# A four-layer graph network: joint products, small steps on GpSimd, another order

## What was changed

There are four parts. In `ORDER` the tokens `b_t.1.*` and `b_t.3.*` (and their `b_tout`) are gone, so that `b_t.0` covers groups 0 and 1, and `b_t.2` groups 2 and 3, in products of 512 columns. The scaling of the probabilities goes from VectorE to GpSimd (`b_p1`, `b_p2`), while the reciprocal of the sums stays on VectorE under a token of its own (`b_r1`, `b_r2`). Newton's step goes to GpSimd (`b_root`, `c_root`), except for the last group of the last layer, where VectorE does it for its graph on a single column; that group's `c_olo` goes the other way, from GpSimd to VectorE. And the whole of `ORDER` is another sequence. The list is shown by its entries of `b_t` and the end alone:

```diff
 ORDER = """
...
-    b_t.0.1@2 ... b_t.0.0@1 b_y.0.1@0 ... b_S.0.0@0 b_t.1.0@3 ... b_t.1.1@3 ... b_t.2.0@1 b_t.2.1@3 ... b_t.3.1@2 ... b_t.3.0@1
+    b_y.0.0@1 ... b_y.0.1@2 ... b_t.0.1@3 ... b_t.0.0@2 ... b_y.1.1@3 b_S.0.0@2 ... b_S.1.0@2 ... b_t.2.0@2 b_t.2.1@0 ... b_S.2.0@0
...
-    c_ohi.3.1 c_olo.3.1 c_norm.2.0 c_stats.3.0 c_O.3.1@0 c_guess.3.0 c_centre.3.0 c_stats.3.1 c_guess.3.1 c_zn.3.0
-    c_centre.3.1 c_zn.3.1 c_gain.2.0""".split()
+    c_root.2.0 c_stats.3.0 c_guess.3.1 c_norm.2.0 c_centre.3.0 c_zn.3.1 c_gain.2.0 c_guess.3.0 c_zn.3.0""".split()
```

```diff
@@ -363,6 +363,19 @@
                 ins.then_inc(pool_chain, 1)
                 gate.wait_ge(pool_chain, links[0])
 
+            def newton(k, q, graphs):
+
+                part = slice(graphs[0], graphs[-1] + 1)
+                link(start(eng.tensor_scalar(rsquare[k][q][:, part, 0], mv[k][q][:, part, 1], LN_EPS, -0.5, ALU.add, ALU.mult)))
+                guess, square, root = (lambda g, t=t: t[k][q][:, g, 0:1] for t in (rguess, rsquare, rstd))
+                gate.wait_ge(*end_of("b_guess" if k == "1" else "c_guess", q))
+                for g in graphs:
+                    ins = start(eng.tensor_scalar(square(g), guess(g), guess(g), square(g), ALU.mult, ALU.mult))
+                link(ins)
+                for g in graphs:
+                    ins = start(eng.tensor_scalar(root(g), square(g), 1.5, guess(g), ALU.add, ALU.mult))
+                return ins
+
             link(eng.memset(ident[:, :], 0.0))
             start(eng.affine_select(out=ident[:, :], in_=ident[:, :], compare_op=ALU.not_equal, fill=1.0,
                                     base=0, pattern=[[-1, P]], channel_multiplier=1)).then_inc(ident_made, 1)
@@ -427,6 +440,23 @@
                         ins = start(eng.tensor_scalar(xT[q][:, c], xT[q][:, c], b3o_all[:, c:c + 1], 1.0, ALU.add,
                                                       ALU.mult))
                     ins.then_inc(done[kind], 1)
+                elif kind in ("b_p1", "b_p2"):
+                    k = kind[-1]
+                    gate.wait_ge(*end_of(f"b_r{k}", q))
+                    for g in range(G):
+                        ins = start(eng.tensor_scalar(prob[q][:, g, :], prob[q][:, g, :], rtotal[k][q][:, g:g + 1], 1.0,
+                                                      ALU.mult, ALU.mult))
+                    ins.then_inc(done[kind], 1)
+                elif kind == "b_root":
+                    gate.wait_ge(*end_of("b_stats", q))
+                    newton("1", q, range(G)).then_inc(done[kind], 1)
+                elif kind == "c_root":
+                    gate.wait_ge(*end_of("c_stats", q, n))
+                    link(newton("3", q, range(G)))
+                    for g in range(G):
+                        ins = start(eng.tensor_scalar(shift[q][:, g:g + 1], mv["3"][q][:, g, 0:1], rstd["3"][q][:, g, 0:1], -1.0,
+                                                      ALU.mult, ALU.mult))
+                    ins.then_inc(done[kind], 1)
                 elif kind == "c_gain":
                     gate.wait_ge(*end_of("c_norm", q, n))
                     gate.wait_ge(spread_loaded, 16)
@@ -434,7 +464,7 @@
                     link(start(eng.tensor_tensor(row[q][:, :, :], row[q][:, :, :], across("g3"), ALU.mult)))
                     start(eng.tensor_tensor(row[q][:, :, :], row[q][:, :, :], across("be3"), ALU.add))\
                         .then_inc(done[kind], 1)
-                elif kind == "c_olo":
+                elif kind == "c_olo" and q < LAST:
                     gate.wait_ge(*end_of("c_ohi", q, n))
                     start(eng.tensor_tensor(loT[q][:, :, n, :], out_of("C", q, n), hiT[q][:, :, n, :].bitcast(fp32), ALU.subtract))\
                         .then_inc(done[kind], 1)
@@ -551,7 +581,7 @@
                     gate.wait_ge(*end_of("b_RT", q))
                     start(act(probT[q][:, :, :], by_graph(ps_of["b_RT", q, 0]), ACT.Copy)).then_inc(done[kind], 1)
                 elif kind == "c_norm":
-                    gate.wait_ge(*end_of("c_zn", q, n))
+                    gate.wait_ge(*end_of("c_root", q, n))
                     for at, g in enumerate(graphs_of(q, n)):
                         ins = start(act(row[q][:, g, :], ps_of["c_O", q, n][:, at * D:(at + 1) * D], ACT.Identity,
                                         scale=rstd["3"][q][:, g, 0:1], bias=shift[q][:, g:g + 1]))
@@ -570,6 +600,16 @@
                 links[0] += 1
                 ins.then_inc(dve_chain, 1)
                 gate.wait_ge(dve_chain, links[0])
+
+            def newton(k, q, part):
+
+                guess, square, root = (t[k][q][:, part, 0] for t in (rguess, rsquare, rstd))
+                link(start(eng.scalar_tensor_tensor(out=square, in0=guess, scalar=-0.5, in1=guess, op0=ALU.mult,
+                                                    op1=ALU.mult)))
+                link(start(eng.scalar_tensor_tensor(out=square, in0=mv[k][q][:, part, 1], scalar=LN_EPS, in1=square,
+                                                    op0=ALU.add, op1=ALU.mult)))
+                return start(eng.scalar_tensor_tensor(out=root, in0=square, scalar=1.5, in1=guess, op0=ALU.add,
+                                                      op1=ALU.mult))
 
             for w in W1c_split:
                 eng.memset(w[:, :, D + 1:D + 2].bitcast(fp32), 0.0)
@@ -603,6 +643,10 @@
                     at = lambda name: columns[:, COLUMNS.index(name) * C:(COLUMNS.index(name) + 1) * C]
                     start(eng.tensor_scalar_mul(b0k_scaled[:, :], at("b0k"), SCALE0)).then_inc(const_made, 1)
                     eng.tensor_scalar_mul(b3k_scaled[:, :], at("b3k"), SCALE0).then_inc(const_made, 1)
+                elif kind == "c_olo" and q == LAST:
+                    gate.wait_ge(*end_of("c_ohi", q, n))
+                    start(eng.tensor_tensor(loT[q][:, :, n, :], out_of("C", q, n), hiT[q][:, :, n, :].bitcast(fp32), ALU.subtract))\
+                        .then_inc(done[kind], 1)
                 elif kind in ("A_max", "C_max"):
                     gate.wait_ge(*end_of(f"{kind[0]}_score", q, 0))
                     gate.wait_ge(*end_of(f"{kind[0]}_score", q, 1))
@@ -659,14 +703,10 @@
                     link(ins)
                     start(eng.reduce_max(nm["1"][q][:, :], prob[q][:, :, :], axis=AX.X, negate=True))\
                         .then_inc(done[kind], 1)
-                elif kind in ("b_p1", "b_p2"):
+                elif kind in ("b_r1", "b_r2"):
                     k = kind[-1]
                     gate.wait_ge(*end_of(f"b_exp{k}", q))
-                    link(start(eng.reciprocal(rtotal[k][q][:, :], total[k][q][:, :])))
-                    for g in range(G):
-                        ins = start(eng.tensor_scalar(prob[q][:, g, :], prob[q][:, g, :], rtotal[k][q][:, g:g + 1], 1.0,
-                                                      ALU.mult, ALU.mult))
-                    ins.then_inc(done[kind], 1)
+                    start(eng.reciprocal(rtotal[k][q][:, :], total[k][q][:, :])).then_inc(done[kind], 1)
                 elif kind == "b_ptout":
                     gate.wait_ge(adjT_loaded[q], 16)
                     gate.wait_ge(*end_of("b_PT", q))
@@ -683,37 +723,23 @@
                     for g in graphs:
                         ins = start(eng.bn_aggr(mv[k][q][:, g, :], stats[k][q][:, g, :]))
                     ins.then_inc(done[kind], 1)
-                elif kind in ("b_zn", "c_zn"):
-                    k = "1" if kind[0] == "b" else "3"
-                    part, graphs = (slice(0, G), range(G)) if k == "1" else (span(q, n), graphs_of(q, n))
-                    gate.wait_ge(*end_of("b_guess" if k == "1" else "c_guess", q, n))
-                    guess, square, root = (lambda g, t=t: t[k][q][:, g, 0:1] for t in (rguess, rsquare, rstd))
-                    for g in graphs:
-                        ins = start(eng.tensor_scalar(square(g), guess(g), guess(g), -0.5, ALU.mult, ALU.mult))
-                    link(ins)
-                    for g in graphs:
-                        ins = start(eng.tensor_scalar(square(g), mv[k][q][:, g, 1:2], LN_EPS, square(g), ALU.add, ALU.mult))
-                    link(ins)
-                    for g in graphs:
-                        ins = start(eng.tensor_scalar(root(g), square(g), 1.5, guess(g), ALU.add, ALU.mult))
-                    link(ins)
-                    if k == "1":
-                        for at, g in enumerate(graphs):
-                            ins = start(eng.tensor_scalar(row[q][:, g, :], ps_of["b_ctx", q, n][:, at * D:(at + 1) * D],
-                                                          mv["1"][q][:, g, 0:1], rstd["1"][q][:, g, 0:1], ALU.subtract,
-                                                          ALU.mult))
-                    elif q < LAST:
-                        for g in graphs:
-                            ins = start(eng.tensor_scalar(shift[q][:, g:g + 1], mv["3"][q][:, g, 0:1], root(g), -1.0,
```

(61 more changed lines are left out.)

21 lines of the change are left out of this document (added).

## What the kernel has to compute

```python
x = _L0_gnn_ref(x, adj, ...)   # 8 heads, bias a_i + c_j + log(adj + 1e-9), plus x
# second layer
q = node_fts @ Wq + bq
k = node_fts @ Wk + bk
scores = jnp.where(mask, -1e+18, jnp.einsum('bod,bid->boi', q, k) / denom)
attn = jnp.where(mask, 0.0, jax.nn.softmax(scores, axis=2))
x = node_fts + jnp.einsum('boi,bie->boe', attn, node_fts) @ Wc
out = (x - mu) * jax.lax.rsqrt(var + 1e-05) * gamma + beta
# third layer: single head, logits q_i + k_j, leaky relu, softmax, plus feats
masked = logits + (1.0 - adj_mat) * NEG_INF
masked = jnp.where(masked >= 0, masked, LEAKY_SLOPE * masked)
out = jnp.einsum('bnm,bmh->bnh', jax.nn.softmax(masked, axis=-1), feat_proj)
# fourth layer: 8 heads, log(clip(adj, 1e-8)), output projection
return _layer_norm(x + out @ Wo.T + bo, gamma, beta)
```

## Baseline

| | before |
|---|---|
| time, median of 3 runs | 145.3 us (144.81 to 145.94) |
| profiled execution | 144.88 us, span 143.0 us on its slowest core |
| TensorE (PE) busy | 130.9 us (92%), 1468 matmuls |
| VectorE (DVE) busy | 111.0 us (78%), 305 instructions |
| ScalarE (ACT) busy | 103.9 us (73%), 342 instructions |
| GpSimd (POOL) busy | 71.3 us (50%), 108 instructions |
| chain that ended last | PE 73%, DVE 19%, issue 3%, ACT 2% |
| `loT` of the fourth layer's output on POOL (L439) | 734 ns each, 8 of them |
| `loT` of group 0 on DVE (L599), the same shape | 416 ns each |
| scaling of probabilities on DVE (L667), in `w0k` and in `w0q` | 322 and 532 ns each, 8 each |
| matmuls of 256 columns in a row, around 15.5 us | a pair starts each 0.24 us |

### Profiler output for the unedited kernel

How to read it: one execution, slowest core, us unless ns; L and a number is a source line. 1 busy time by engine, 2 the same in 40 slices (tenths; PEclk the granted TensorE clock), 3 DMA queues, 4 the chain that set the end, 5 groups by cost and what they waited for, 6 DMA issues and landing times.

```text
span 143.0 us, 3943 instructions; the slowest of 8 cores (141.5 to 143.0 us)
## 1 busy us (share of the span) xinstructions
PE 130.9 (92%) x1468; PEld 116.6 (82%) x1468; DVE 111.0 (78%) x305; ACT 103.9 (73%) x342; POOL 71.3 (50%) x108
## 2 busy tenths in 40 slices
...
DMA packets 4050, 7.60 MB, mean 53 GB/s; under 512 B 576, under 2 KB 1856, under 8 KB 3904
## 3 DMA queue, kind: packets, MB, share of 16 engines
...
q10 hardware_dynamic: 144, 0.02, 0.1%
...
## 4 chain that ended last, share of the span: by engine, by line
PE 73%; DVE 19%; issue 3%; ACT 2%; POOL 0%; DVEq 0%; POOLq 0%
PE psum L792 59%; PE psum L795 13%; DVE stats L681 3%; DVE pT L622 2%; DVE w0q L667 2%; DVE inverseT L640 1%; DVE rsquare L695 1%; DVE rstd L698 1%; DVE row L702 1%; DVE rsquare L692 1%; DVE turned L636 1%; DVE mv L684 1%; DVE outT L648 1%; DVE row L713 1%; DVE inverse L639 1%
## 5 line engine op out<-in xcount | busy, mean ns | idle before, releaser
L514 ACT ACTIVATE expS<-psum,negmax 128x128 f32<-128x128 f32 x128 | 36.3, 408 | 3.3 <-DVE negmax L609 2.8
L374 POOL TENSOR_TENSOR loT<-xT,hiT 128x256 fp32r<-128x256 f32 x22 | 16.2, 744 | 24.4 <-ACT hiT L465 24.2
L609 DVE TENSOR_REDUCE negmax<-psum 128x4 f32<-128x512 f32 x32 | 20.6, 682 | 6.7 <-PE psum L792 6.6
L622 DVE SCALAR_TENSOR_TENSOR pT<-adjT,psum 128x512 f32<-128x512 f32 x32 | 21.2, 678 | 3.6 <-PE psum L795 3.3
L795 PE MATMUL psum<-ident,expS 128*128 128x128 f32 x128 | 18.9, 276 | 0.0
L795 PEld LDWEIGHTS psum<-ident,expS 128*128 128x128 f32 x128 | 14.5, 140 | 1.7 <-ACT expS L514 0.6
L439 POOL TENSOR_TENSOR loT<-outT,hiT 128x256 fp32r<-128x256 f32 x8 | 5.7, 734 | 19.4 <-ACT hiT L561 19.2
L465 ACT ACTIVATE hiT<-xT 128x256 fp32r<-128x256 f32 x24 | 9.9, 424 | 2.8 <-DMA xT<-xT_in 2.3
L792 PE MATMUL psum<-kT,qT 32*128 32x128 f32 x256 | 9.4, 283 | 0.0
L792 PEld LDWEIGHTS psum<-kT,qT 32*128 32x128 f32 x256 | 7.9, 186 | 1.3 <-issue 1.0
L792 PE MATMUL psum<-pT,picks 128*32 128x256 f32 (+1 forms) x144 | 8.6, 361 | 0.0
...
## 6 DMA issues: line engine op xcount, KB each, us to landing
...
w<-w_in SPq DMA_DIRECT2D x1, 1024.0 KB, 12.9
...
```

Of the source, the lines that this page charges most:

```text
L374: start(eng.tensor_tensor(loT[q][:, n], xT[q][:, n], hiT[q][:, n].bitcast(fp32), ALU.subtract))\
L514: last = start(act(expS[:, t % EXPS, m, :], tiles[:, n, m // G, m % G, :], ACT.Exp, bias=negmax[:, n, m:m + 1]))
L609: start(eng.reduce_max(negmax[:, n, :], tiles[:, n].rearrange("p c g j -> p (c g) j"), axis=AX.X, negate=True)).then_inc(done[kind], 1)
L622: start(eng.scalar_tensor_tensor(out=pT[:, t % OUTS].rearrange("p c g i -> p c (g i)"), in0=merged(adjT[q][:, :, :]), scalar=least, in1=ps ...
```

## On the chip

New time over old: 1.013, so slower.

The changed kernel is slower, by 1.3%. Two of its executions took 146.86 and 146.96 us, against a median of 144.81 us for five executions of the kernel before (144.68 to 145.94): a ratio of 1.013, 95% interval 1.0066 to 1.0195. Executions in which cores stand at a clearly lower granted clock, or which are over 1.5% above the fastest of their kernel, are left out of every comparison; here these are three of the changed kernel's five, with cores at 0.82 and 159.75 to 160.81 us. The profiled execution took 146.96 us, with a span of 145.3 us on its slowest core.

The account below looks back on a forecast made before the run. The prediction took TensorE to bound the kernel nearly everywhere, busy 130.9 of 143.0 us. Its terms, -0.2 -1.3 -0.3, made -1.8 us, from 145.3 to 143.5 us, with 141.0 to 146.0 as the range.

Parts of the forecast that it names:

- joint products: Products of 512 columns remove 24 matmuls and as many weight loads, not columns; TensorE gains about 0.2 us.
- less idle time in the middle: In 50-80 us, a shorter VectorE queue gives back 1.3 us of the 2.5 us idle on TensorE.
- the last group's lo part on VectorE: At the end, it takes 0.42 instead of 0.73 us on VectorE, which gives 0.3 us.
- the new list: The new order of the whole kernel, put at no gain by itself.
- The way named to the other side: Eight 0.4 us waits for a second engine's queue eat the gain; joint product delays first scores: 147.0 us; slower by over 1%: 0.14.

## Looking back

### Why the prediction was wrong

The forecast was 1.8 us faster than 145.3 us, by three terms (joint products 0.2 us, less idle time in the middle 1.3 us, the last group's lo part on VectorE 0.3 us), with the new list counted as nothing, and Newton's step for the last group, rewritten on VectorE, counted without any wait. The measured ratio was 1.013, some 2 us slower.

**Main cause.** Two things whose cost the forecast had put at nothing: the new form of the last group's small steps (0.6 to 0.9%) and the place of one tiny product at the start (0.8 to 1.1%). Four combinations show it, each as a ratio to the kernel before on its own chip:

| | tiny product moved to the front (the change) | behind the first projection, as before |
|---|---|---|
| last group's steps with two tensor inputs (the change) | 1.013 | 1.0055 |
| with one tensor input, as before | 1.0075 | 0.9961 |

With the steps' old form and the tiny product's old place the loss is gone, at 0.9961 (0.9919 to 1.0003). The 1.013 rests on two executions and its interval overlaps that of 1.0075, so the sizes are rough; the traces show the two mechanisms directly. The one that every core pays is the form of the steps. Newton's step for the last group (three small operations that refine the inverse root) stayed on VectorE, but was rewritten from tensor by per-partition scalar to tensor by tensor. Steps of 0.16 us then took 1.10 and 1.11 us, because each started beside a GpSimd product of 1.26 us and ended with it; from TensorE's last pair of matmuls to VectorE's last operation it became 5.23 us in place of 3.62. With the new form alone in the old kernel it grew to 4.66 us and the time by 0.5% (0.09 to 0.94%). The Trainium skill, SBUF — State Buffer, "Who interferes with whom", says that a VectorE instruction with two SBUF inputs contends with a GpSimd instruction that reads SBUF, and one with at most one SBUF input, outside the two-port modes, does not. The trace agrees on both sides: 1.10 us with two tensors against 0.21 us with one, beside the same product.

**The start.** The other part is TensorE's lower pace. The new list puts two tiny products (eight passes of one and two columns) in a row after the first matmuls on the identity, where there had been four passes and then a projection. On three of eight cores of the profiled execution pairs of 256 columns then started 0.43 us apart until 10.6 to 11.26 us, in place of 0.24 us from 8 us on at the latest; their last product of K came at 13.1 to 13.4 us, not 11.9. The time is that of the slowest of eight cores, so some late cores are enough. With only the place of the tiny product different, 8 of 8 executions in place of 2 of 10 (on two chips) had a core of 144 us or more, and the ratio was 1.0075 in place of 0.9961. In the profiles the late cores are the five that ran all eight passes at the lower pace, 0.21 us apart; 19 cores that ran four passes so, in kernels with four, were not late. Why some cores run these first passes at the lower pace and others at 0.11 us, in one execution of one program, stays open. One core of the kernel with the tiny product put back was late as well, but after an idle time of 0.99 us and with the clock column at 0.59: a pace lost and not one that rose late. The Trainium skill, TensorE: Matmul & The Clock Gate, "Back-to-back issue gap", gives the gap of a matmul by itself at the lower level as its columns / 1.2 in ns, an estimate of 213 ns for 256 columns. The trace's 215 ns agrees.

**The middle: direction right, 1.0 us in place of 1.5.** The forecast expected 1.3 us of idle time back from VectorE's relief and 0.2 us from the joint products. The stretch from the last product of K to the last group's projection fell from 121.79 to 120.83 us, and TensorE's idle time in 50-80 us from 2.46 to 1.52 us (medians of the cores). But 0.19 us of idle time came up in 80-110 us and 0.33 us in 110-125 us, so over the whole stretch it fell only from 3.58 to 3.14 us: the term of 1.3 us measured 0.44. The other half microsecond was not traced to a cause. The joint product did about as computed: 393 ns for 512 columns against 281 for 256, ScalarE's copies of it 2.8 us in all in place of 3.9. Its own worth was not run.

**"The last group's lo part on VectorE gives 0.3 us at the end": wrong in sign.** It was sized by duration (0.42 against 0.73 us) and not by the wait that it ends. The lo part is the remainder of the rounded features, which the last of a projection's three passes needs. Before, both lo parts on GpSimd were done while TensorE was at work, and its last projection ran without a gap in 1.77 us. In the new list the two graphs come one after the other, and VectorE does the second lo part behind a statistic and a centring: TensorE waits 0.31 us for the hi part and 0.38 us for the lo part, and first to last pair take 2.83 us. That gives back all that the middle had won: from the last product of K to TensorE's last pair it is 123.56 us before and 123.62 after. List and lo part were not separated here.

**"The new order I put at no gain by itself": wrong.** It holds the start's loss, and it cannot be judged apart from the move: with both causes of the loss undone and scalings and roots back on VectorE in the same list, the kernel took 154.12 us against 145.58, since ScalarE waited 4.21 us for a shift behind VectorE's maxima and TensorE stopped for 4.20 us.

**The way named to the other side did not bring the loss.** It was waits for GpSimd's queue in the middle. They are there (VectorE waited 3.4 us in all for GpSimd's roots), a scaling costs GpSimd 0.37 us, not 0.3, and the moved work added 14.9 us to it, not 11; yet the middle became shorter. The two GpSimd products that VectorE's steps waited for at the end were on GpSimd before the change as well.
